# VectorE closes a block of the second layer among the first products of the next block

## What was changed

VectorE no longer closes a block right behind its last product. The sum of the two chains now follows the second product of the next block's first tile, and the positive part the fourth. The last block is closed as before, behind the loop. The count that each step of `d_step` stands for is changed to fit, and so are the waits of SyncE, GpSimd and TensorE that use it; the tiles and buffers stay the same.

```diff
--- before.py
+++ after.py
@@ -38,6 +38,7 @@
 A_BANKS = 2
 ADDS = HALF
 CHAIN = 4 * HALF + 2
+SUM, PART = 4 * HALF, 4 * HALF + 1
 
 
 X_AT = 0
@@ -69,7 +70,14 @@
 
 def chain_count(block, step):
 
-    return CHAIN * block + step + 1
+
+    if isinstance(block, int) and block == 0 and step < 4:
+        return step + 1
+    if step == SUM:
+        return CHAIN * (block + 1) + 1
+    if step == PART:
+        return CHAIN * (block + 1) + 4
+    return CHAIN * block - 2 + (1, 2, 4, 5)[step] if step < 4 else CHAIN * block + 1 + step
 
 
 def late_tile(S, e, k):
@@ -257,7 +265,8 @@
 
             def load_xt(S, p):
 
-                wait_count(sp, d_step, 2 * BLOCKS * CHAIN * (S - 1))
+                if not isinstance(S, int) or S > 1:
+                    sp.wait_ge(d_step, chain_count(2 * BLOCKS * (S - 1) - 1, PART))
                 x = x_dram[S, :, :]
                 turned = bass.AP(tensor=x.tensor, offset=x.offset, ap=[[D // 4, 128], [WIDE, F], [1, D // 4]],
                                  runtime_checks=x.runtime_checks)
@@ -325,7 +334,8 @@
                         between()
                 pool.wait_ge(pool_step, ADDS * n + HALF - 1)
 
-                wait_count(pool, d_step, chain_count(n - 2, 1))
+                if not isinstance(n, int) or n > 1:
+                    pool.wait_ge(d_step, chain_count(n - 2, 1))
                 pool.tensor_tensor(t_sum[:, s, :], total[:, 0:2 * N], total[:, 2 * N:4 * N], ALU.add)\
                     .then_inc(pool_step, 1)
 
@@ -506,13 +516,14 @@
                                   u[:, few, :, :].rearrange("p s e i -> p s (e i)"), AX.X, ALU.add)\
                     .then_inc(s1_ready, 1)
 
-            def add_tile(S, p, e, q, i):
+            def add_tile(S, p, e, q, i, p_before):
 
                 n = BLOCKS * (2 * S + e) + q
                 dve.wait_ge(d_ready, HALF * n + i + 1)
                 if i == 0:
                     dve.wait_ge(pool_step, ADDS * (n + 1))
                 tile = P[:, A_BANKS + i, :]
+                behind = i == 0 and not (isinstance(n, int) and n == 0)
                 for j in range(4):
                     step = 4 * i + j
                     at = acc[:, q % 2, N * (j % 2):N * (j % 2) + N]
@@ -523,17 +534,25 @@
                     dve.scalar_tensor_tensor(product if step == 4 * HALF - 1 else at, product,
                                              x_of(p, e, q, 4 * HALF + step), before, ALU.mult, ALU.add)\
                         .then_inc(d_step, 1)
-                if i == HALF - 1:
-                    last = tile[:, 3 * N:4 * N]
-                    dve.wait_ge(d_step, chain_count(n, 4 * HALF - 1))
-                    dve.tensor_tensor(last, last, acc[:, q % 2, 0:N], ALU.add).then_inc(d_step, 1)
-                    dve.wait_ge(d_step, chain_count(n, 4 * HALF))
-                    if e == 0 and q == 0:
-                        wait_count(dve, s2_summed, S - 1)
-                        dve.tensor_scalar(s2_parts[:, p, :], last, 0.0, None, ALU.max).then_inc(d_step, 1)
-                    else:
-                        dve.scalar_tensor_tensor(s2_parts[:, p, :], last, 0.0, s2_parts[:, p, :], ALU.max, ALU.add)\
-                            .then_inc(d_step, 1)
+                    if behind and j == 1:
+                        add_sum(n - 1, (q - 1) % 2)
+                    if behind and j == 3:
+                        add_part(n - 1, S if e or q else S - 1, p_before, (e, q) == (0, 1))
+
+            LAST = P[:, A_BANKS + HALF - 1, 3 * N:4 * N]
+
+            def add_sum(n, s):
+                dve.wait_ge(d_step, chain_count(n, 4 * HALF - 1))
+                dve.tensor_tensor(LAST, LAST, acc[:, s, 0:N], ALU.add).then_inc(d_step, 1)
+
+            def add_part(n, S, p, opens):
+                dve.wait_ge(d_step, chain_count(n, SUM))
+                if opens:
+                    wait_count(dve, s2_summed, S - 1)
+                    dve.tensor_scalar(s2_parts[:, p, :], LAST, 0.0, None, ALU.max).then_inc(d_step, 1)
+                else:
+                    dve.scalar_tensor_tensor(s2_parts[:, p, :], LAST, 0.0, s2_parts[:, p, :], ALU.max, ALU.add)\
+                        .then_inc(d_step, 1)
 
             def low_w1(k):
                 dve.wait_ge(w1_hi_ready, k + 1)
@@ -572,7 +591,7 @@
                             S0, e0, q, i = late_tile(S, e, n // 2)
                             if (e, n // 2) == (0, LAG):
                                 dve.wait_ge(xt_loaded[p], 16 * (S_half + 1))
-                            add_tile(S0, p if S0 is S else 1 - p, e0, q, i)
+                            add_tile(S0, p if S0 is S else 1 - p, e0, q, i, 1 - p if (e0, q) == (0, 0) or S0 is not S else p)
                         if ahead:
                             if n in Z1_AT:
                                 product_z1(c + 1, p1, e1, half1, Z1_AT.index(n))
@@ -595,7 +614,12 @@
 
             steps(dve, step)
             for k in range(PER - LAG, PER):
-                add_tile(SUPERS - 1, (SUPERS - 1) % 2, 1, k // HALF, k % HALF)
+                add_tile(SUPERS - 1, (SUPERS - 1) % 2, 1, k // HALF, k % HALF, (SUPERS - 1) % 2)
+            dve.wait_ge(d_step, chain_count(BLOCKS * CHUNKS - 1, 4 * HALF - 1))
+            dve.tensor_tensor(LAST, LAST, acc[:, 1, 0:N], ALU.add).then_inc(d_step, 1)
+            dve.wait_ge(d_step, CHAIN * BLOCKS * CHUNKS - 1)
+            dve.scalar_tensor_tensor(s2_parts[:, 1, :], LAST, 0.0, s2_parts[:, 1, :], ALU.max, ALU.add)\
+                .then_inc(d_step, 1)
 
             dve.wait_ge(s2_summed, SUPERS)
             dve.tensor_copy(s2[:, EARLY:B], TAIL_S2).then_inc(s2_ready, 1)
@@ -643,12 +667,13 @@
             def tile_d(S, e, q, i):
                 n = BLOCKS * (2 * S + e) + q
 
-                wait_count(pe, d_step, chain_count(n - 1, CHAIN - 1 if i == HALF - 1 else 4 * i + 3))
+                if not isinstance(n, int) or n > 0:
+                    pe.wait_ge(d_step, chain_count(n - 1, PART if i == HALF - 1 else 4 * i + 3))
                 products(P[:, A_BANKS + i, :], e, q, HALF + i, d_ready, is_first(S) and e == 0)
 
             def close_s2(S, p, dst):
 
-                pe.wait_ge(d_step, 2 * BLOCKS * CHAIN * (S + 1))
+                pe.wait_ge(d_step, CHAIN * BLOCKS * CHUNKS if is_last(S) else chain_count(2 * BLOCKS * (S + 1) - 1, PART))
                 pe.matmul(dst, s2_parts[:, p, :], ind[:, :], start=True, stop=True).then_inc(s2_summed, 1)
 
             def unit(n):
```

## What the kernel has to compute

```python
def _cin_forward(inputs, filters):          # inputs (512, 32, 32)
    x0 = inputs
    prev = inputs
    outs = []
    for W in filters:                       # (1, 32*32, 128), (1, 32*128, 128)
        z = jnp.einsum('bhd,bmd->bhmd', x0, prev)
        b, h, m, d = z.shape
        z = z.reshape(b, h * m, d)
        cur = jnp.einsum('bpd,pn->bnd', z, W[0])
        cur = jax.nn.relu(cur)
        prev = cur
        outs.append(cur)
    return jnp.sum(jnp.concatenate(outs, axis=1), axis=-1)
...
h = jnp.concatenate([z, dense_ctx], axis=1)
h = jnp.maximum(h @ W_top1 + b_top1, 0.0)
h = jnp.maximum(h @ W_top2 + b_top2, 0.0)
y = h @ W_top3
```

## The kernel as it stood

| what | value |
|---|---|
| time, median of 3 runs | 913.13 us (912.57 to 913.54) |
| the profiled execution's own time | 913.48 us |
| its span in the trace | 911.4 us |
| mean granted TensorE clock | 0.98 |
| PE (matmuls) busy | 863.9 us, 95% |
| PEld (weight loads) busy | 652.6 us, 72% |
| DVE (VectorE) busy | 788.8 us, 87% |
| POOL (GpSimd) busy | 716.1 us, 79% |
| ACT (ScalarE) busy | 646.3 us, 71% |
| L523 DVE products of the chains, in all | 2048, some 342 ns each |
| L529 DVE sum of the two chains | 128, 299 ns each |
| L535 DVE positive part (without each super's first) | 112, 291 ns each |

### Profiler output for the unedited kernel

The page is one execution under the profiler, slowest core; times in us unless marked ns, Lnnn a source line. Parts: engine busy times, 40 slices in busy tenths (PEclk is TensorE's granted clock), DMA queues, the critical chain, the costliest instruction groups (busy, mean ns, idle before and its releaser), DMA issues.

```text
span 911.4 us, 17664 instructions
## 1 busy us (share of the span) xinstructions
PE 863.9 (95%) x3488; PEld 652.6 (72%) x3488; DVE 788.8 (87%) x2585; ACT 646.3 (71%) x2213; POOL 716.1 (79%) x661
## 2 busy tenths in 40 slices
PE   2298999999999999999999999999999999999997
PEld 2166777777777777777777777677777777777765
DVE  3169999999989998999989999899989999999745
ACT  2176777777777877777777777778777777787742
POOL 6077888888888888888888888888888888777632
PEclk9599999999999999999999999999999999999998
DMA  6970441708062250807144170805325080610000
GB/s 177 182 158 3 93 67 34 126 4 156 4 140 22 68 91 13 146 4 150 9 105 56 28 130 3 157 3 117 43 68 92 3 155 3 147 9 0 1 1 0
DMA packets 85590, 63.10 MB, mean 69 GB/s; under 512 B 71537, under 2 KB 77553, under 8 KB 83442
## 3 DMA queue, kind: packets, MB, share of 16 engines
q1 hardware_dynamic: 79666, 57.33, 34.5%
q0 software_dynamic: 4096, 2.11, 1.4%
q10 hardware_dynamic: 1728, 2.75, 0.9%
HBM read 59.00 MB, written 3.16 MB: 68 GB/s over the span
## 4 chain that ended last, share of the span: by engine, by line
POOL 48%; PE 31%; issue 9%; DMA 4%; DVE 4%; POOLq 2%; ACT 1%; SPq 0%; DVEq 0%; ACTq 0%
POOL t L323 34%; POOL gathered L311 9%; PE P L629 8%; PE P L633 8%; PE P L632 8%; POOL t_sum L329 5%; PE acc L621 4%; DVE acc L523 2%; DMA R<-x_dram 2%; DMA gathered<-tables,rows_now 1%; ACT t L390 1%; DMA x_dram<-gathered 1%; POOLq L322 1%; PE acc L670 1%; PE x_ps L670 1%
## 5 line engine op out<-in xcount | busy, mean ns | idle before, releaser
L390 ACT ACTIVATE t<-P,xT 128x128 f32<-128x128 f32 x2048 | 578.1, 380 | 178.0 <-PE P L633 172.1
L323 POOL TENSOR_TENSOR t<-t 128x512 f32<-128x512 f32 x384 | 496.9, 1294 | 135.7 <-ACT t L390 110.7
L523 DVE SCALAR_TENSOR_TENSOR acc<-P,xT,acc 128x128 f32<-128x128 f32 x1664 | 467.2, 341 | 55.1 <-PE P L633 34.1
L629 PE MATMUL P<-w_hi,u_hi 128*128 128x512 f32 x1024 | 455.9, 445 | 10.4 <-ACT t L390 7.7
L633 PE MATMUL P<-w_hi,u_lo 128*128 128x512 f32 x1024 | 401.4, 392 | 0.0
L632 PE MATMUL P<-w_lo,u_hi 128*128 128x512 f32 x1024 | 400.0, 391 | 0.0
L629 PEld LDWEIGHTS P<-w_hi,u_hi 128*128 128x128 f32 x1024 | 192.9, 188 | 88.2 <-ACT t L390 19.1
L632 PEld LDWEIGHTS P<-w_lo,u_hi 128*128 128x128 f32 x1024 | 193.1, 189 | 64.5 <-issue 30.1
L633 PEld LDWEIGHTS P<-w_hi,u_lo 128*128 128x128 f32 x1024 | 192.5, 188 | 41.5
L621 PE MATMUL acc<-z,w 128*128 128x512 f32 x256 | 132.5, 602 | 21.6 <-DVE z L477 21.6
L311 POOL DMA_INDIRECT gathered<-tables,rows_now x128 | 123.6, 966 | 22.7 <-issue 6.0
(11 more groups left out here) (83 smaller groups left out, 206.5 us busy)
## 6 DMA issues: line engine op xcount, KB each, us to landing
R<-x_dram SPq DMA_DIRECT2D x64, 512.0 KB, 11.2
X<-x_dram SPq DMA_DIRECT2D x64, 256.0 KB, 4.5
w_raw<-w ACTq DMA_DIRECT2D x8, 256.0 KB, 5.6
gathered<-tables,rows_now POOLq DMA_INDIRECT x128, 2.4
x_dram<-gathered SPq DMA_DIRECT2D x16, 128.0 KB, 1.7
xT<-x_dram SPq DMA_DIRECT2D x16, 128.0 KB, 12.4
x_dram<-gathered SPq DMA_DIRECT2D x16, 64.0 KB, 2.0
wt<-w_top SPq DMA_DIRECT2D x2, 512.0 KB, 10.8
```

The costliest lines, as they stand in the source:

```text
L323: pool.tensor_tensor(total, total, t[:, s, k, :], ALU.add).then_inc(pool_step, 1)
L390: op = act.activation(t[:, q % 2, i, N * j:N * j + N], P[:, k % A_BANKS, N * j:N * j + N], ACT.Copy, scale=x_of(p, e, q, 4 * i + j))
L523: dve.scalar_tensor_tensor(product if step == 4 * HALF - 1 else at, product, x_of(p, e, q, 4 * HALF + step), before, ALU.mult, ALU.add)\
L629: pe.matmul(dst, hi, w1_hi[:, columns], start=True, stop=False)
```

## Timing with the edit

About level: a run takes 0.34% less time than it did.

The changed kernel takes 910.03 us (median of 7 runs, 909.15 to 911.05) where the kernel before takes 913.20 us (7 runs): a ratio of 0.9966, with a 95% interval of 0.9954 to 0.9978. That is 3.2 us, or 0.34%, less. The profiled execution took 910.88 us, with a span of 908.8 us and a mean granted clock of 0.978.

A forecast was written before the change was run, and what follows sets the result against it. TensorE was taken to bound the middle of the kernel. Turns and tail summed to -2.1 - 0.2 = -2.3 us, with 0.2 us taken off for the bank's late release, giving 911.0 us, range 909.0 to 913.6 us.

The forecast's parts named there:

- TensorE bounds the kernel, and VectorE counts only behind a turn and in the tail: Whole kernel: TensorE 95% busy in the middle; VectorE limits only just behind a loop turn, resuming 3.15 us late, and in the tail.
- Each block costs VectorE 0.18 us less: At each block's end, two back-to-back dependences go, saving about 0.12 + 0.07 us; 23 us over 128 blocks, nearly all becoming idle time.
- Six turns of 0.36 us, 2.1 us: Behind each turn, two block ends bring z16's low part 0.36 us sooner, cutting a 0.5 us stall; six turns give 2.1 us.
- the two small terms: A 0.2 us gain in the tail, and 0.2 us taken off the gain for the last bank's late release.
- Bank 5 comes free late behind a turn, 0.2 us: After a turn, the later positive part stalls TensorE's next matmul into that bank some 0.2 us, mostly swallowed by the shortened stall.
- 0.2 us in the tail: In the tail, the last block but one gains 0.18 us before the 13 products; the last block keeps its dependences.
- a stall at every block, 917 us: Rival: the bank's late release stalls TensorE at all 128 blocks, about 917 us at 0.05 us each; slower by over 0.2%: 0.14.

## Review

### Why the prediction was right in its range, and wrong in how it came about

**The main cause.** The change made the kernel 0.34% faster (ratio 0.9966, 3.2 us). By the traces and by most of the timed runs, the larger part of it is an effect that nobody had meant: VectorE resumes sooner when its loop turns. The change took 16 instructions out of VectorE's loop of some 690 and so moved its branch from instruction 1010 to 994; behind the branch VectorE restarts (starts its first product) 0.76 us after TensorE's first weight load, and before it was 1.19 us. With the code of the kernel before moved by 60 one-element memsets ahead of the loop, and nothing else changed, VectorE restarted after 0.80 us and the kernel gained 0.20% (ratio 0.9980, 0.9971 to 0.9989). With all blocks but the two behind each turn closed late, and the restart early, it gained 0.28% (0.9972, 0.9963 to 0.9981). The second cause is the forecast one: the shorter block ends bring VectorE from its restart to the low part of z16 in 13.20 us instead of 13.87. Together they took TensorE's waits for VectorE out of the five chunks in which the loop turns. In the single traces, the chunk (the work on 16 samples, some 26 us) with a turn and the one behind it take, on average:

| VectorE's restart | block ends behind a turn as before | shorter |
|---|---|---|
| late (branch at 1008 or 1010) | 53.14 us | 53.03 and 52.97 us |
| early (branch elsewhere) | 52.71 and 52.77 us | 52.60 to 52.69 us |

So the sooner restart is worth about 0.4 us a turn, 2 us over five turns, and the shorter ends about 0.1 us a turn, 0.5 us in all. The third part is the chunk behind the loop's entry, 29.72 us before and 28.96 after, in which VectorE is busy for 28.9 of the 29.7 us. There the block ends are the cause: it stayed at 29.70 us where the code alone was moved, and took 28.99 us with all blocks closed late and the late restart. The sum is 3.3 us, and 3.2 were measured. With only the two blocks behind each turn closed late, and a late restart, the timed gain was about 1.2 us (medians 912.97 and 914.18 us), more than the 0.6 us of its trace; timed parts are uncertain by about 0.1% each.

**"TensorE bounds the kernel, and VectorE counts only behind a turn and in the tail": right, but for the entry.** TensorE was busy for 863.9 us before and after, and the 17 chunks away from the turns and the entry took 437.4 and 437.2 us in sum. Nearly all of the 20.3 us that VectorE saved became its own idle time. The stretch behind the loop's entry was missing from the list: there VectorE was behind too, and 0.76 us came from it.

**"Each block costs VectorE 0.18 us less": too small.** Behind a turn, a block end saved 0.66 / 2 = 0.33 us. (Over the whole kernel VectorE's busy time fell by 20.3 / 128 = 0.16 us a block, but busy time leaves the gaps between dependent starts out.) The prediction took the two dependent starts, 0.38 and 0.33 us, and set 0.26 us against each. It left out that the instruction behind the positive part had also started late where a wait came first (0.32 us behind it in one case), and the sum and the positive part cost less than a product at their new places, 0.19 and 0.20 us. The Trainium skill, "VectorE: DVE Perf Modes", section "The DRAIN you can't avoid", says that the next instruction starts once the pipeline of the one ahead is empty, and that one which is not held starts earlier. The trace agrees with the second: independent products of 0.34 us start 0.26 us apart. The sum, which waits for the semaphore of the product ahead, started 0.38 us behind it.

**"Six turns of 0.36 us, 2.1 us": the sum came near by luck.** This is the step that failed. It let every turn take the 0.36 us of two shorter block ends out of TensorE's stall, 2.1 us in all, and with the two small terms forecast a gain of 2.1 us; 3.2 us were measured. There are five turns, not six. And the saving on VectorE's side was not what TensorE got: with the two blocks behind each turn closed late and the restart still late, VectorE saved the 0.66 us and TensorE got 0.11 us a turn, because bank 5 then came free late; the weight load into it had up to 0.64 us of idle time ahead of it. The changed kernel is spared this wait because VectorE restarts earlier, and the earlier restart itself, about 0.4 us a turn, was not in the prediction at all. It took the 3.15 us of idle time at the turn ("issue") as fixed, but with the same work in the loop that changes with where the branch lies in the code. A term that was not foreseen filled the place of one that was counted too high.

**"Bank 5 comes free late behind a turn, 0.2 us": a real wait, but not in the changed kernel.** There the positive part ended at 368.01 us, just before TensorE's weight load into bank 5 at 368.24. In the two kernels that closed these blocks late and also restarted late, the wait was there, 0.37 to 0.64 us of idle time at nine of ten turns.

**"0.2 us in the tail": not seen.** From the last weight load of the low part of z16 to the last sum of s2 it was 56.00 us before and 56.04 after. The last group of matmuls into bank 5 did move back, by 1.07 us against that weight load (its start had been forecast 0.8 us later), and cost nothing, as forecast.

**The other side, "a stall at every block, 917 us", did not come.** Away from the turns, the loop's entry and the tail no weight load waited more than 0.24 us for bank 5's positive part, and those chunks did not get longer. In the chunk behind the entry one wait for it took 1.75 us (87.92 us, after), and that chunk is shorter all the same.

**Why a turn costs VectorE time.** Its idle time of 2.7 to 3.6 us at every turn ends with "issue", no semaphore, while 5 to 7 packets of code of 8 KB are fetched within 20 us around it. The Trainium skill, "Runtime: NRT & Kernel Launch", section "Instruction fetch mechanics", says that code is prefetched only in sequence and that a taken branch to code outside the current window stalls until it is fetched. The trace agrees in that VectorE has such an idle time at each of the five taken branches. Why it is some 0.5 us longer with the branch at 1008 or 1010 was not shown. A prefetch that has just begun when the branch comes would fit and is a guess; the fetch of one more packet by itself does not do it: the kernel with the branch at 1016 fetched it too and restarted at 0.67 us.

**What stays open.** In the changed kernel with its branch moved back to 1010 by 16 memsets, the trace shows the late restart and 52.97 us for the two chunks at a turn (before 53.14, changed 52.60), which is 1.9 us more over five turns; yet five timed runs gave 0.9965 (0.9951 to 0.9979), the ratio of the unmoved kernel. Three of the five had a higher granted clock (0.982 to 0.983) than any of the kernel before beside them (0.977 to 0.981). At equal clock, by an estimate of 0.5 us for each 0.001 of it that all the timed runs give, the late restart costs some 0.9 us, uncertain by about 0.7 us. So the timed runs point the same way as the trace, but whether the restart is worth 1 or 2 us in the changed kernel is not settled. The 0.20% for the place of the code is measured in the kernel before.

### What to carry to other kernels

Price an engine's saving where that engine is late (here behind the turns of a loop and behind its entry), and not by its number of instructions: 20 us of VectorE's time became 3 us of the kernel's. When an edit changes the number of instructions in a loop, compare the engine's restart after the branch in both traces before giving the gain to the idea: moving the code alone was worth 0.2% here, as much as the idea itself or more. An operation put between independent ones of its engine can cost half of what it costs in a chain, but look up who waits for its result where its engine is late.

### What the runs showed of the hardware that was not expected

- VectorE's idle time at a taken loop branch depends on the branch's place in its code. Measured from TensorE's restart, it resumed after 1.19 to 1.41 us with the branch at instruction 1008 or 1010 and after 0.67 to 0.80 us at 994, 996, 1016, 1054 and 1070. In the pairs that differ by memsets ahead of the loop alone (1010 and 1070 in the kernel before; 994, 1010, 1016 and 1054 in the changed one) the work in the loop is the same.
- A loop body twice as long halves the turns but makes each dearer: chunks with a turn took 29.65 and 27.99 us and not 27.44, and TensorE itself waited 2.6 and 2.5 us with "issue", where it had waited 1.0 to 1.2 us for ScalarE. Behind the first of these waits its granted clock fell to 0.50. Three turns fewer brought 2.6 us and not 5.
- A 128x128 sum or positive part of VectorE started 0.38 and 0.33 us behind the start of the instruction that it depends on. Put where what it needs is long done, it delays the next instruction by 0.19 to 0.20 us.
